# Small low-rank path first with staggered passes, and projections, row maxima and expert splits at other places around the attention units

### What does this kernel compute?

```python
# x: (2, 512, 512); four blocks, each x = x + layernorm(block(layernorm(x)))
def _L0_attn_ref(x, ...):           # weights in 4-bit codes, scaled by groups of 64
    q, k, v = (lin_lora(x, dequant(codes[i], scales[i]), A[i], B[i]) for i in range(3))
    o = lin_lora((q + k + v) / 3.0, dequant(codes[3], scales[3]), A[3], B[3])
    x1 = x + o
    h = silu(lin_lora(x1, W_g, A[4], B_g)) * lin_lora(x1, W_u, A[5], B_u)
    return x1 + lin_lora(h, W_down, A_down, B_down)
def _L0_ffn_ref(x, ...):            # base product + 8 low-rank experts weighted by sparsemax
def _L1_attn_ref(x, Wqkv, Wo):      # 32 heads of 16, one key and value head, causal, alibi
    qkv = x @ Wqkv
    scores = jnp.where(causal, q @ k.T * scale + alibi, NEG_INF)
    return softmax(scores) @ v @ Wo
def _L1_ffn_ref(x, W_gate, b_gate, W_e, b_e):   # the mean of the top 2 of 8 relu experts
```

### What does the change do?

The low-rank matrices are cut in two: a first part (the columns of the q, k and v weights) is loaded, split, stored and read back by itself, and the rest later. The Prelu passes of weight blocks 2 to 7 run staggered, block by block, instead of in pairs. VectorE's list at the start is written out in a new order. The transposes of token tiles 4 to 7 move from the main PSUM ring to the low-rank ring and behind it in time. In the first gate and up products the order of the first four tiles changes. Behind this, the query projection of the last block of heads and the value projection move from steps 6 and 7 to steps 8 and 9, ten of the 24 groups of maxima of steps 8 and 9 move on into the units, six expert weights are split at units 13 to 34 in place of 28 to 36, with their high halves on ScalarE in place of VectorE, and their loads are issued earlier.

```diff
         OW = [grid(56 * K, KC, D, F16), grid(60 * K, KC, D, F16)]
         L_FLAT = (LA_N + LB_N) // 4
+        LORA_PARTS = ((slice(0, 512), ((0, 1024), (LA_N, LA_N + 1024))),
+                      (slice(512, L_FLAT), ((1024, LA_N), (LA_N + 1024, LA_N + LB_N))))
         L32 = at(64 * K, L_FLAT)
...
         j_hf = [(j, hf) for hf in range(HF) for j in range(KC)]
-        main = [("T", tt) for tt in range(TT)] + [("m", *t) for t in j_hf] + [("o", *t) for t in j_hf]
-        for oc in range(OC):
-            for hf in range(HF):
-                main += [("g", oc, hf), ("u", oc, hf)]
+        main = [("T", tt) for tt in range(4)] + [("m", *t) for t in j_hf] + [("o", *t) for t in j_hf]
+        g_order = [(oc, hf) for pair in range(OC // 2) for hf in range(HF) for oc in (2 * pair, 2 * pair + 1)][:4]
+        g_order += [(oc, hf) for oc in range(2, OC) for hf in range(HF)]
+        g_index = {t: i for i, t in enumerate(g_order)}
+        for t in g_order:
+            main += [("g", *t), ("u", *t)]
         ring_main = Ring(S, "main", banks(0, 4), main)
-        ring_lora = Ring(S, "lora", banks(4, 2, 2), range(4, N_HU))
+        ring_lora = Ring(S, "lora", banks(4, 2, 2), [4, 5, ("T", 4), ("T", 6)] + list(range(6, N_HU)))
         ring_d = Ring(S, "down", banks(0, 2), range(TT))
...
         proj_split = [key for p in proj for key in p if key[0] != "v"]
-        proj_at = {(6, i): [proj[0][i]] for i in range(5)}
-        proj_at[7, 0] = [proj[0][5]]
+        proj_at = {(6, i): [proj[0][i]] for i in range(4)}
+        proj_at[TT, 0] = [proj[0][4]]
+        proj_at[TT + 1, 0] = [proj[0][5]]
...
         max_groups = [(tt, h) for tt in range(TT) for h in range(0, HEADS, max_heads(tt))]
-        places = [((TT, i), 2) for i in range(1, 5)] + [((TT + 1, i), 4 if i == 4 else 3) for i in range(5)]
+        places = [((TT, i), 2) for i in range(1, 5)] + [((TT + 1, 0), 2), ((TT + 1, 1), 4)]
...
         N_EARLY = 5
         early_piece_at = {59: [0], 60: [1, 2], 62: [3], 63: [4]}
-        split_at = {28: [0], 30: [1], 32: [2], 33: [3], 35: [4], 36: [5]}
+        split_at = {13: [0], 17: [1], 23: [2], 27: [3], 31: [4], 34: [5]}
...
         first_lines += [(NCH - 2, 1), (NCH - 1, 1)]
+        EARLY_Q = 14
+        early_lines = [(0, 2), (0, 3), (1, 2), (1, 3), (2, 2), (2, 3), (3, 2), (3, 3), (4, 2), (0, 4), (4, 3), (1, 4),
+                       (5, 2), (2, 4), (5, 3), (3, 4), (0, 5), (4, 4), (1, 5), (5, 4), (2, 5), (0, 6), (3, 5), (1, 6),
+                       (4, 5), (2, 6), (5, 5), (3, 6), (0, 7), (4, 6), (1, 7), (5, 6), (2, 7), (3, 7), (4, 7), (5, 7)]
+        assert sorted(early_lines) == [(i, n) for i in range(NCH) for n in range(2, 8)]
+
         def line_count(i, n):
...
-            sp.dma_start(L32, I["lora"]).then_inc(S("lora_in"), 16)
+            sp.dma_start(L32[:, 0:512], I["lora_first"]).then_inc(S("lora_in0"), 16)
             load_codes(4)
             load_codes(5)
             sp.dma_start(X[:, 4:8, :], I["x"][:, 4:8, :]).then_inc(S("x_in1"), 16)
             load_scales(1)
             load_scales(2)
+            sp.dma_start(L32[:, 512:L_FLAT], I["lora_rest"]).then_inc(S("lora_in1"), 16)
             load_codes(6)
             load_codes(7)
...
                 for row, half in ((16, 1), (32, 0), (48, 0), (64, 1)):
                     src = q_dram[half][P * j:P * j + P, tokens].rearrange("(h d) t -> d h t", d=HD)
-                    sp.dma_start(QX[row:row + HD, 8 * j:8 * j + 8, tokens], src).then_inc(S(f"qx{b}"), 16)
+                    sp.dma_start(QX[row:row + HD, 8 * j:8 * j + 8, tokens], src).then_inc(S("qx0_last" if late else f"qx{b}"), 16)
...
                         if n:
                             qk_load(mine[n - 1])
-                        if n == 1 and b:
+                        if n == 2 and b:
                             minus_max_rows(1)
...
                 for tt in range(2, TT):
                     minus_max_rows(tt)
+                    for e in {5: (2,), 6: (3, 4, 5)}.get(tt, ()):
+                        load_piece(NW + e)
                     if tt == 4:
                         rings_p[1].wait_full(sp, ("v", 1))
                         sp.dma_start(BEB, broadcast(I["b_e"], P)).then_inc(S("b_e_in"), 16)
-            for i in range(NW + 2, NW + NE):
+            for i in range(NW + 6, NW + NE):
...
                 high(hu_weight(n, 0), WB[n % 8].rearrange("p (k o) -> p k o", k=2), 1.0, S("w_high"))
+            def x_high(tt):
+
+                pair = ("T", tt - tt % 2)
+                ring_lora.wait_full(act, pair)
+                high(XT[0][:, :, P * tt:P * tt + P], ring_lora.at(pair)[:, tt % 2, :].rearrange("p (k t) -> p k t", k=KC), 1.0,
+                     S("At_high"))
+
             def x_deviation(tt):
...
                 p, q = qq // 4, qq % 4
-                chain = [(i, n) for i in range(NCH) for n in duo(p)] if p else first_lines
-                for i, n in chain[q * len(chain) // 4:(q + 1) * len(chain) // 4]:
+                if p == 0:
+                    lines = first_lines[3 * q:3 * q + 3]
+                elif p < 4:
+                    lines = early_lines[3 * qq - 12:3 * qq - 9]
+                else:
+                    chain = [(i, n) for i in range(NCH) for n in duo(p)]
+                    lines = chain[q * len(chain) // 4:(q + 1) * len(chain) // 4]
+                if qq == 8:
+                    for tt in range(4, 8):
+                        x_deviation(tt)
+                if qq == 14:
+                    for tt in (6, 7):
+                        x_high(tt)
+                for at_line, (i, n) in enumerate(lines):
+                    if at_line == 2 and qq == 11:
+                        w_high(4)
+                    if at_line == 2 and qq == 13:
+                        w_high(5)
                     line(i, n)
-                if qq == 12:
-                    w_high(4)
-                if qq == 13:
-                    w_high(5)
                 if q == 1 and p > 3:
                     for n in duo(p - 1):
                         w_high(n)
+                if qq in (2, 9):
+                    lora_high((2, 9).index(qq))
                 if qq == 3:
-                    lora_high()
-                for half in range(2):
-                    for tt in range(4 * half, 4 * half + 4):
-                        if qq == 3 + half:
-                            x_deviation(tt)
-                        if qq == 6 + 4 * half:
-                            t_high("A", tt, ring_main, ("T", tt))
+                    for tt in range(4):
+                        x_deviation(tt)
+                if qq == 6:
+                    for tt in range(4):
+                        t_high("A", tt, ring_main, ("T", tt))
+                if qq == 12:
+                    for tt in (4, 5):
+                        x_high(tt)
...
                 minus_max_all(("p", i))
+            def expert_high(e):
+                slot, loaded, count, _ = stage(NW + e)
+                act.wait_ge(loaded, 16 * count)
+                if e == 0:
+                    act.wait_ge(S("qk_out0"), 32 * (len(proj_split) // 2))
+                    act.wait_ge(S("qk_out1"), 32 * (len(proj_split) // 2))
+                high(EW[e][0], slot.rearrange("p (k d) -> p k d", k=KC), WSCALE, S("expert_high"))
+
             def a_high(tt):
                 ring = tail_ring(("aT", tt))
                 ring.wait_full(act, ("aT", tt))
...
                     ring_sc.wait_full(act, key)
                     nc.scalar.activation(PT4[:, u % 2, 2 * half:2 * half + 2, :], ring_sc.at(key),
                                          ACT.Exp).then_inc(ring_sc.free(key), 1)
-                for i in range(4):
-                    minus_max_all(("u", u, i))
+                    for i in (2 * half, 2 * half + 1):
+                        minus_max_all(("u", u, i))
+                for e in split_at.get(u + 1, []):
+                    expert_high(e)
                 if u == LEAD_AT:
                     for t in range(LEAD):
                         a_high(t)
-
-            def expert_high(e):
-                slot, loaded, count, _ = stage(NW + e)
-                act.wait_ge(loaded, 16 * count)
-                high(EW[e][0], slot.rearrange("p (k d) -> p k d", k=KC), WSCALE, S("expert_high_act"))
             deviation("C", "y", 0, EPS * WSCALE ** 2)
...
                 V.tensor_tensor(v, ring_lora.at(n), v, ALU.add).then_inc(ring_lora.free(n), 1)
-            for n in duo(0):
+            def x_low(tt):
+
+                pair = ("T", tt - tt % 2)
+                cols_ = slice(P * tt, P * tt + P)
+                dve.wait_ge(S("At_high"), tt + 1)
+                low(XT[1][:, :, cols_], ring_lora.at(pair)[:, tt % 2, :].rearrange("p (k t) -> p k t", k=KC), 1.0,
+                    XT[0][:, :, cols_], ring_lora.free(pair) if tt % 2 else S("Ax_low"))
+
+            for n in range(4):
                 warp(n)
-            for qq in range(4 * STEPS_A):
+            for tt in range(4):
```

(177 more changed lines are left out.)

### What does the profiler show before the change?

How to read it: one execution, slowest core, us unless ns; L and a number is a source line. 1 busy time by engine, 2 the same in 40 slices (tenths; PEclk the granted TensorE clock), 3 DMA queues, 4 the chain that set the end, 5 groups by cost and what they waited for, 6 DMA issues and landing times.

```text
span 806.1 us, 10554 instructions
## 1 busy us (share of the span) xinstructions
PE 732.6 (91%) x4046; PEld 345.6 (43%) x4046; DVE 608.2 (75%) x1070; ACT 419.2 (52%) x574; POOL 5.6 (1%) x18
## 2 busy tenths in 40 slices
PE   0459999999999999999779899999899999999996
PEld 0324444444444555554545335333235444444442
DVE  7987989999986666554688676767868787666866
ACT  6998999999985311111101454654563333222422
POOL 0100000000000000000000000000000000000000
PEclk9969999999999999999869999999999999999998
DMA  9961312221441302008022902000250000000000
GB/s 327 265 149 52 106 66 73 85 79 53 127 149 64 135 1 28 1 19 142 3 28 53 212 4 107 2 2 1 106 209 1 1 14 14 13 1 14 14 14 26
DMA packets 22937, 55.59 MB, mean 69 GB/s; under 512 B 4312, under 2 KB 11800, under 8 KB 20616
## 3 DMA queue, kind: packets, MB, share of 16 engines
q1 hardware_dynamic: 22312, 51.89, 22.7%
q0 software_dynamic: 576, 3.03, 1.5%
HBM read 49.38 MB, written 5.54 MB: 68 GB/s over the span
## 4 chain that ended last, share of the span: by engine, by line
PE 77%; DVE 10%; ACT 9%; issue 2%; DMA 2%; SPq 0%; DVEq 0%; ACTq 0%
PE psum L1357 41%; PE psum L1566 9%; ACT arena L663 6%; PE psum L1648 4%; PE psum L1525 4%; PE psum L1489 3%; DVE arena L1133 3%; PE psum L1633 3%; PE psum L1608 3%; ACT arena L649 2%; PE psum L1348 2%; PE psum L1526 1%; PE psum L1635 1%; DVE arena L1197 1%; PE psum L1656 1%
## 5 line engine op out<-in xcount | busy, mean ns | idle before, releaser
L1357 PE MATMUL psum<-arena 128*128 128x512 f16 (+3 forms) x1984 | 383.8, 352 | 1.7 <-DVE arena L919 1.6
L1357 PEld LDWEIGHTS psum<-arena 128*128 128x128 f16 x1984 | 178.2, 98 | 201.6 <-issue 2.6
L663 ACT ACTIVATE arena<-arena 128x1024 f32<-128x1024 f32 x174 | 171.1, 1059 | 5.4 <-DVE arena L937 5.2
L1133 DVE TENSOR_REDUCE arena<-psum 128x1 f32<-128x512 f32 (+3 forms) x176 | 107.7, 638 | 41.9 <-PE psum L1526 40.3
L826 ACT ACTIVATE arena<-psum 128x1024 f32<-128x1024 f32 x80 | 80.5, 1022 | 73.4 <-PE psum L1635 36.9
L649 ACT ACTIVATE arena<-psum 128x512 f16<-128x512 f32 (+1 forms) x74 | 39.8, 567 | 128.7 <-PE psum L1348 53.0
L919 DVE SCALAR_TENSOR_TENSOR arena<-psum,arena 128x512 f16<-128x512 f32 (+1 forms) x74 | 46.0, 642 | 70.8 <-ACT arena L649 70.6
L1525 PE MATMUL psum<-arena 80*128 80x128 f16 (+3 forms) x256 | 72.4, 323 | 10.0 <-DVE arena L1133 7.9
L868 ACT ACTIVATE arena<-arena 128x512 f32<-128x512 f32 x64 | 45.5, 720 | 60.8 <-DVE arena L1280 60.6
L1566 PE MATMUL psum<-arena 128*128 128x512 f16 (+1 forms) x370 | 74.0, 351 | 0.0
L1633 PE MATMUL psum<-arena 80*128 80x512 f16 x160 | 58.2, 384 | 2.5 <-DVE arena L1133 2.1
(11 more groups left out here) (103 smaller groups left out, 659.1 us busy)
## 6 DMA issues: line engine op xcount, KB each, us to landing
arena<-in_w_e SPq DMA_DIRECT2D x8, 1024.0 KB, 4.8
arena<-in_codes_gu SPq DMA_DIRECT2D x14, 512.0 KB, 4.3
arena<-in_codes_attn SPq DMA_DIRECT2D x8, 512.0 KB, 11.3
arena<-in_x SPq DMA_DIRECT2D x4, 1024.0 KB, 7.3
arena<-q_half SPq DMA_DIRECT2D x32, 128.0 KB, 5.2
arena<-in_codes_down SPq DMA_DIRECT2D x7, 512.0 KB, 4.9
arena<-in_scales_down SPq DMA_DIRECT2D x14, 256.0 KB
q_half<-arena SPq DMA_DIRECT2D x16, 128.0 KB, 2.0
```

Of the source, the lines that this page charges most:

```text
L663: nc.scalar.activation(WB[n % 8], WB[n % 8], ACT.Prelu, bias=bias, scale=scale, alpha=slope).then_inc(S("line"), 1)
L1133: V.tensor_reduce(MX[:, tt, h:h + g], ring.at(key)[:, 0:g * w].rearrange("p (g w) -> p g w", g=g), AX_X, ALU.max).then_inc(ring.free(key), 1)
L1357: ins = mm(dst, l, r, start=(i == 0), stop=(i == len(pairs) - 1))
```

### How long did it take before?

| what | us |
|---|---|
| median of three | 806.41 |
| the profiled execution | 807.9 |
| its span | 806.1 |
| TensorE (PE) busy | 732.6 (91%) |
| VectorE (DVE) busy | 608.2 (75%) |
| ScalarE (ACT) busy | 419.2 (52%) |

### Faster or slower?

Change in run time: +0.58%.

The changed kernel took 813.28 us (median of seven, 809.92 to 813.65) against 806.67 us for the kernel before (806.18 to 808.75): 1.0058 times as long, 95% interval 1.0043 to 1.0074. It is slower, by about half a per cent, and outside the range that was forecast. The profiled execution took 810.06 us, with a span of 808.3 us. The seven runs lie in two groups, three at 809.9 to 810.1 us and four at 813.3 to 813.7 us with a slightly lower granted clock (0.964 to 0.966 in the mean, against 0.969 to 0.970), and the traced one is of the first.

The account below looks back on a forecast made before the run. VectorE's list bound the start, TensorE up to 370 us, VectorE's maxima and layer-norm chain about 385 to 450 us, both engines the units; 806.4 - 3.5 (start) - 2 (steps and units) = about 801 us, range 796 to 806.

Parts of the forecast that it names:

- the start: Ahead of the first product: about 6 us off VectorE's list, 2.4 us of transposes falling between the product's halves, 3.5 us counted.
- the steps: Last two steps before the units: about 8 us from moved maxima, perhaps 2 us from moved projections.
- the units: Attention units after the steps: lose about 7 us, so that this half of the change gains 1 to 3 us.
- the first product comes earlier and the gain lasts: Start: 3.5 us gained at the first product; it stays, as TensorE hardly pauses from 60 to 370 us.
- ten maxima moved out of step 9: Step 9: ten of sixteen maxima move into the units; pairs ran every 1.6 us, so about 8 us go.
- moving a query and the value projection to the last two steps: Steps before the units: a 2.6 us projection leaves a busy step, the value projection fills TensorE's 4.24 us wait; perhaps 2 us.
- a late load of the last query block: Last two steps: this load may eat the perhaps 2 us that the moved projections gain.
- The ten moved groups: Units: ten maxima more cost TensorE about 0.33 us each, 3.3 us.
- the late last maxima: Units: last transposed maxima come two places ahead of their reader; their way takes about 6 us, of which 4.5 us show.
- The earlier expert splits: Units: expert splits among maxima cost perhaps 3.5 us.
- a wait of 4.5 us that goes: Units: the wait for late expert weights, stretching four units up to 584.05 about 4.5 us too long, goes.
- The way to the other side that was named: Late second low-rank part at the start, and splits and the maxima-waiting unit stalling beyond count: 809 us; slower 0.13.

### Why was the prediction wrong?

The forecast was 801 us, faster; the kernel took 813.28 us where before took 806.67 us. The main cause of the loss is one order in the list of SyncE, the engine that issues these transfers. The loads of a query block stand behind the next block's stores; the change moved the last block's projection from step 6 to step 8, and so held back the loads of the block before it, whose data had been stored for some 20 us. The first row maxima of step 8 need that block, and TensorE stood for 6.9 us, with all later work behind it. With those loads issued ahead of SyncE's wait for the last block, and nothing else edited, the kernel took 801.06 us instead of 811.61 us on the same chip (before: 807.84 us there). That this is the forecast's number is partly chance: against the forecast's terms the start gained 0.9 us more, the steps some 2 us more (the first unit came 16.3 us earlier, 11.9 us beyond the start's 4.4, where at most 10 were forecast), and the units lost 2.5 us more.

- That the first product comes earlier and the gain lasts was right. 3.5 us were forecast, and some 4.4 us came. The first product began 6.1 us earlier, its second half 4.7 us earlier since four transposes now stand between the halves, and the first matmul of the down product 4.4 us earlier (262.0 against 266.4); with the changes at the start alone the kernel took 803.32 us against 807.84 us.
- That ten maxima moved out of step 9 free about 8 us there was right in kind: with them put back, the stretch from the last base product of step 8 to the first unit grew from 41.2 to 48.0 us, 6.8 us.
- That moving a query and the value projection to the last two steps gains perhaps 2 us, which "a late load of the last query block may eat", so that at worst nothing is gained, is the step that failed. The part left behind did shrink: the work up to the last down matmul came 4.7 us earlier beyond the start's 4.4 us. But step 8 (from there to its last base product) grew from 18.0 to 26.0 us. The block that was late was not the last one, which has a semaphore of its own and was in time, but the third, whose loads were queued behind the last one's stores. The forecast had no term for a block whose data was ready but whose load stood further down SyncE's list. With those loads issued ahead step 8 took 17.5 us, and TensorE's wait for queries was gone.
- What the late block cost is more than its wait: 10.5 us between the medians, 9.0 us between two traced spans, for a wait of 6.9 us. 7.2 us are there when the maxima begin and 8.4 us at the end of the step: the work behind the wait ran at the lower clock level (0.50) for about 5.5 us, against about 3 us with the loads ahead. Two traces of the changed kernel, with spans of 808.3 and 809.8 us, show where 1.4 us of their difference arise: the units took 162.2 and 163.6 us, and the granted clock from 580 to 590 us, behind the wait for the last maxima, was 0.83 in one and 0.66 in the other. Why the runs of the changed kernel and of the one with the loads ahead spread by 4 to 7 us stays open otherwise.
- That the units lose about 7 us was right in kind and too low: they lost 9.6 us (152.6 to 162.2). The ten moved groups and the late last maxima, forecast at 3.3 and 4.5 us, made nearly all of it: with the groups put back the units took 153.3 us and the kernel 807.17 us. The wait for the last maxima was 3.5 us. Left out of the forecast was the clock, which was 0.83 in two stretches of 10 us of the units (540 to 550 and 580 to 590 us) and full there with the groups back; by an estimate, two times 3.4 us at half the clock, that is up to 3.4 us. The earlier expert splits, for which 3.5 us of cost were set against a wait of 4.5 us that goes, came out even within 1 us; the two terms were not measured apart.
- So the sum: 4.4 us gained at the start, 3.0 us in the steps where 8 to 10 were forecast, 9.6 us lost in the units, which is the 2.2 us that the traced span is longer. The medians lie further apart, 3.8 us on one chip and 6.6 us in the first comparison; the traces do not show where the rest arises.
- The way to the other side that was named, late low-rank data at the start, did not come: among TensorE's waits there is none for the low-rank data any more, where before there was one of 5.5 us. Its other half, units that stall more than counted, came with 2.6 us (9.6 against 7).

### What carries over to other kernels?

When a producer is moved in time, walk the list of every engine that serves it, the one that issues DMAs first: whatever stands behind its wait in that list moves with it, also what belongs to another block. A list that runs "one behind" (store the new, then load the old) is cheap while the steps are even, and turns any gap between two producers into lateness of the older data. And a round trip that each tile needs (here 5.2 us from the transposed maxima to the unit that reads them) wants its distance kept when work is pushed back into the loop that needs it.

### What did the runs show of the hardware?

A queue can be idle with ready data behind it. Between 366.7 and 385.8 us SyncE's rows show neither a store nor a load of query blocks, though the third block's data was in memory; SyncE was waiting for a semaphore further up its list. The Trainium skill ("DMA: Bandwidth & Descriptors", section "Anatomy of one DMA — SWDGE (gpsimd) path") says that any wait for a semaphore happens on the issuing sequencer, before dispatch, and that the DMA engines themselves don't wait. The trace agrees for SyncE's queue here: with the third block's four loads moved ahead of the wait, they and the second block's four went out from 364.92 us on, and with the wait ahead of them they went out at 386.67 us or later.

One wait of 6.9 us for a DMA cost about 9 us of span. The lag grew from 7.2 us at the first maxima to 8.4 us at the end of the step, and the work behind the wait ran at the lower clock level (0.50, 1.2 GHz) for about 5.5 us, against about 3 us where the loads went out earlier. The wait itself did not bring the clock down: it fell at about 385 us in both kernels, after TensorE had stood for 2.35 us ahead of the step's transposes.

A fall of the clock can come when the work has begun again. TensorE waited 3.53 us for the last maxima, until 581.44 us; the granted clock was still 1.00 from 580 to 582 us, then 0.72 from 582 to 584 and 0.50 from 584 to 586 us, with TensorE busy throughout the last two stretches.
